# GAT layer and top-2 mixture of experts: diagonal and score addition from VectorE to ScalarE, end of the pipeline reordered

**Trace summary.** How to read it: one execution, slowest core, us unless ns; L and a number is a source line. 1 busy time by engine, 2 the same in 40 slices (tenths; PEclk the granted TensorE clock), 3 DMA queues, 4 the chain that set the end, 5 groups by cost and what they waited for, 6 DMA issues and landing times.

```text
span 882.3 us, 23214 instructions
## 1 busy us (share of the span) xinstructions
PE 799.8 (91%) x6536; PEld 693.7 (79%) x6537; DVE 609.0 (69%) x1695; ACT 372.1 (42%) x744; POOL 490.4 (56%) x491
## 2 busy tenths in 40 slices
PE   7898879788883399999999999999999999999993
PEld 6676667666663299999999899889899998899982
DVE  6899998899888656666656665566575575566652
ACT  3675664575652143333333333333343343333330
POOL 4324888688876745545545355355365454455554
PEclk9998896898755599999999999999999999999997
DMA  6454666565544633323324223233233232233221
GB/s 168 118 163 151 206 192 195 181 195 180 185 140 150 207 104 94 112 71 107 108 79 109 73 85 96 74 97 94 78 102 99 66 114 75 81 105 105 77 66 61
DMA packets 76174, 105.02 MB, mean 119 GB/s; under 512 B 19534, under 2 KB 58574, under 8 KB 76114
## 3 DMA queue, kind: packets, MB, share of 16 engines
q1 hardware_dynamic: 56434, 52.63, 22.5%
q0 software_dynamic: 19104, 50.63, 16.9%
q10 hardware_dynamic: 576, 1.07, 0.3%
HBM read 60.58 MB, written 45.53 MB: 120 GB/s over the span
## 4 chain that ended last, share of the span: by engine, by line
PE 57%; DVE 19%; issue 9%; DMA 8%; POOL 2%; ACT 1%; DVEq 1%; SPq 1%; POOLq 1%; ACTq 0%
PE bank L1472 11%; PE bank L1474 11%; PE bank L1473 11%; PE bank L1499 6%; PE bank L1500 6%; PE bank L1501 5%; DMA xs<-out_dram,yidx 3%; PE bank L1459 3%; DVE wmax L1038 2%; DVE wall L1054 2%; DVE uu L920 2%; DVE stats L873 2%; DVE x1s L923 2%; DMA out_dram<-xs,yidx 1%; DVE stats L867 1%
## 5 line engine op out<-in xcount | busy, mean ns | idle before, releaser
L1472 PE MATMUL bank<-rows,wall 128*128 128x256 f16 (+1 forms) x1136 | 298.9, 268 | 0.9 <-DVE xs L1237 0.9
L1474 PE MATMUL bank<-rows,wall 128*128 128x256 f16 (+1 forms) x1136 | 298.9, 268 | 0.0
L1473 PE MATMUL bank<-rows,wall 128*128 128x256 f16 (+1 forms) x1136 | 298.8, 268 | 0.0
L653 POOL DMA_INDIRECT out_dram<-xs,yidx x128 | 129.7, 1013 | 161.4 <-DVE xs L1260 134.7
L792 ACT ACTIVATE exh<-xs 128x512 f16<-128x512 f32 (+1 forms) x142 | 86.4, 609 | 285.0 <-DVE xs L1237 285.0
L644 POOL DMA_INDIRECT xs<-out_dram,yidx x128 | 137.3, 1073 | 82.6 <-DMA out_dram<-xs,yidx 37.1
L591 POOL DMA_INDIRECT disp<-rows,idx x128 | 134.3, 1049 | 57.4 <-issue 51.0
L1260 DVE SCALAR_TENSOR_TENSOR xs<-bank,gate,xs 128x256 f32<-128x256 f32 (+1 forms) x142 | 65.2, 469 | 121.3 <-DMA xs<-out_dram,yidx 107.1
L1499 PE MATMUL bank<-wall,exh 128*128 x540 | 147.3, 273 | 0.5
L1500 PE MATMUL bank<-wall,exh 128*128 x540 | 147.2, 273 | 0.0
L1501 PE MATMUL bank<-wall,uu 128*128 x540 | 147.2, 273 | 0.0
(11 more groups left out here) (206 smaller groups left out, 1166.0 us busy)
## 6 DMA issues: line engine op xcount, KB each, us to landing
wst<-in_L_ffn_W_dram SPq DMA_DIRECT2D x24, 512.0 KB
x1s<-disp SPq DMA_DIRECT2D x36, 260.0 KB, 2.9
xs<-in_x_dram SPq DMA_DIRECT2D x16, 512.0 KB, 5.0
out_dram<-x1s SPq DMA_DIRECT2D x16, 512.0 KB, 5.4
whs<-disp SPq DMA_DIRECT2D x28, 260.0 KB, 2.9
adjs<-in_adj_dram SPq DMA_DIRECT2D x16, 128.0 KB, 4.9
disp<-rows,idx POOLq DMA_INDIRECT x128, 4.0
xs<-out_dram,yidx POOLq DMA_INDIRECT x128, 2.8
```

Source lines behind the costliest of these rows:

```text
L653: v.indirect_dma_start(out_rows, bass.IndirectOffsetOnAxis(ap=tokens_of(t)[:, j:j + 1], axis=0), yr[t % 2][:, j, :], None, bounds_check=T - 1,
L1472: v.matmul(dst, hi, xh[:, k, :], start=(k == 0), stop=False)
L1473: v.matmul(dst, hi, xl[:, k, :], start=False, stop=False)
L1474: last = v.matmul(dst, lo, xh[:, k, :], start=False, stop=(k == KD - 1))
```

**Starting point.**

| what | value |
|---|---|
| time, median of 3 | 881.78 us |
| the profiled execution | 884.13 us, span 882.3 us |
| busy over the span: PE / DVE / ACT / POOL | 799.8 / 609.0 / 372.1 / 490.4 us |
| stretch 0 to 300 us of the span | first stage |
| share of the chain that ended last: PE, DVE | 57%, 19% |
| DVE on that chain, largest lines | wmax L1038 2%, wall L1054 2%, uu L920 2% |

**Task.**

```python
# x (128, 64, 256), adj (128, 64, 64); 8 experts, hidden 512, top 2
def _L0_gnn_ref(hidden_state, adjacent_matrix, W, a):
    Wh = jnp.einsum('bsi,io->bso', hidden_state, W)
    Wh1 = Wh @ a[:OUT_F, :]
    Wh2 = Wh @ a[OUT_F:, :]
    e = Wh1 + jnp.swapaxes(Wh2, 1, 2)
    e = jax.nn.leaky_relu(e, negative_slope=ALPHA)
    attention = jnp.where(adjacent_matrix > 0.5, e, NEG_INF)
    attention = jax.nn.softmax(attention, axis=1)
    h_prime = jnp.einsum('bst,bto->bso', attention, Wh)
    return jax.nn.elu(h_prime)
...
x = x + _L0_gnn_ref(_layernorm(x), adj, W, a)
# each token goes to the two experts with the largest logits (xt @ Wg + bg);
# their outputs are weighted by a softmax over these two logits
x = x + _L0_ffn_ref(_layernorm(x), Wg, bg, W1, W3, W2)
```

**Patch.** ScalarE makes `diag` in four activations (one for each tile, with the row score as scale) and adds the column scores in four (as bias), where VectorE did each in one instruction; the semaphores count four for each group. In the steps at the end of the first stage, VectorE's three `weights_low` of the last pair move behind the placing of the pair before, TensorE's `ranks` moves behind a transposition, and GpSimd computes the last `rstds` ahead of two dispatches.

```diff
@@ -616,10 +616,15 @@
                         dispatch(last, 1, 2)
                     if last.exists(NG):
                         dispatch(last, 1, 3)
+                    ending = back.known and back.number == NG - 1
                     if new.exists(NG):
                         dispatch(new, 0, 0)
+                    if ending:
+                        rstds(front2, back)
+                    if new.exists(NG):
                         dispatch(new, 0, 1)
-                    rstds(front2, back)
+                    if not ending:
+                        rstds(front2, back)
 
             run_steps(pool, step)
 
@@ -699,12 +704,27 @@
             def projected(g, j):
                 act.wait_ge(wh_done, G * g.number + j + 1)
 
-                after(act, ps_e_read, g.number - 1)
+                after(act, bc_done, g.number - 1)
                 after(act, att_done, G * (g.number - 2) + j + 1)
                 if j == 0:
                     act.wait_ge(rstd_ready, g.number + 1)
                 v.activation(whs[g.slot2][:, j, :], ps_wh[j % 2][:, 0:D + 2], ACT.Copy,
                              scale=rs1[g.slot2][:, j:j + 1]).then_inc(whs_ready, 1)
+
+            def diagonal(g):
+                act.wait_ge(whs_ready, G * (g.number + 1))
+                after(act, bc_done, g.number)
+                for j in range(G):
+                    v.activation(diag[:, j, :], eye64[:], ACT.Copy, scale=whs[g.slot2][:, j, D:D + 1])\
+                        .then_inc(diag_ready, 1)
+
+            def scores(g):
+
+                act.wait_ge(bc_done, g.number + 1)
+                after(act, max_ready, g.number)
+                for j in range(G):
+                    v.activation(ee[:, j, :], ps_e[:, j * S:(j + 1) * S], ACT.Identity,
+                                 bias=whs[g.slot2][:, j, D + 1:D + 2]).then_inc(ps_e_read, 1)
 
             def att_exp(g):
 
@@ -736,6 +756,8 @@
                     attended_exp(back, 1)
                 if k % 2 == 0 and Group(q, k - 4).exists(NG):
                     gate_exp(Group(q, k - 4))
+                if here.exists(NG):
+                    scores(here)
                 if old.exists(NG):
                     x1_turned(old, 0)
                 if front.exists(NG):
@@ -757,6 +779,8 @@
                     norm2(old, 1)
                     norm2(old, 2)
                     norm2(old, 3)
+                if front.exists(NG):
+                    diagonal(front)
                 if scaled_here(k) and here.exists(NG):
                     split_weights(here.pair, 0)
                     split_weights(here.pair, 1)
@@ -872,22 +896,9 @@
                 dve.wait_ge(x1_ready, NH * g.number + j // H + 1)
                 c2.tick(v.bn_stats(stats[:, 1, j, :], x1s[g.slot2][:, j, :]))
 
-            def diagonal(g):
-                dve.wait_ge(whs_ready, G * (g.number + 1))
-                w1c = whs[g.slot2][:, :, D:D + 1].to_broadcast([P, G, S])
-                after(dve, bc_done, g.number)
-                v.tensor_tensor(diag[:], eye64[:].unsqueeze(1).to_broadcast([P, G, S]), w1c, ALU.mult)\
-                    .then_inc(diag_ready, 1)
-
-            def scores(g):
+            def leaky_relu(g):
                 c3.begin(g.number)
-                w2c = whs[g.slot2][:, :, D + 1:D + 2].to_broadcast([P, G, S])
-                dve.wait_ge(bc_done, g.number + 1)
-                v.tensor_tensor(ee[:], ps_e[:, 0:G * S].rearrange("p (j s) -> p j s", j=G), w2c, ALU.add)\
-                    .then_inc(ps_e_read, 1)
-
-            def leaky_relu(g):
-                dve.wait_ge(ps_e_read, g.number + 1)
+                dve.wait_ge(ps_e_read, G * (g.number + 1))
                 c3.tick(v.scalar_tensor_tensor(out=lk[:], in0=ee[:], scalar=SLOPE, in1=ee[:], op0=ALU.mult,
                                                op1=ALU.min))
 
@@ -1068,12 +1079,9 @@
                 after_next, front, here, back = (Group(q, k + i) for i in (2, 1, 0, -1))
                 odd = k % 2 == 1
                 if here.exists(NG):
-                    scores(here)
+                    leaky_relu(here)
                 if after_next.exists(NG):
                     stats1(after_next, 0)
-                if here.exists(NG):
-                    leaky_relu(here)
-                if after_next.exists(NG):
                     stats1(after_next, 1)
                 if here.exists(NG):
                     score_max(here)
@@ -1085,7 +1093,7 @@
                 if k == 1:
                     weights_low(0, 2)
                 ready = Group(q, k - 2)
-                if not odd and ready.exists(NG) and not (ready.known and ready.number == 0):
+                if not odd and ready.exists(NG) and not (ready.known and ready.pair in (0, NPAIR - 1)):
                     weights_low(ready.pair, 2)
                 if here.exists(NG):
                     inverse(here)
@@ -1105,22 +1113,21 @@
                 if scaled_here(k) and here.exists(NG):
                     weights_scale(here.pair)
                 norm_variances(after_next, back)
+                if here.known and here.number == NG:
+                    for m in range(3):
+                        weights_low(NPAIR - 1, m)
+                    inverse_scales()
                 if k == -2:
                     score_columns()
                 if k == -1:
                     weights_max(0)
-                if front.exists(NG):
-                    diagonal(front)
                 if odd and Group(q, k - 3).exists(NG):
                     route(Group(q, k - 3))
-                if scaled_here(k) and here.exists(NG):
+                if scaled_here(k) and here.exists(NG) and not (here.known and here.pair == NPAIR - 1):
                     weights_low(here.pair, 0)
                     weights_low(here.pair, 1)
                 if not odd and k > 0 and here.exists(NG):
                     weights_max(here.pair)
-                if here.known and here.number == NG:
-                    inverse_scales()
-
             run_steps(dve, step)
 
 
@@ -1328,7 +1335,7 @@
             def penalties(g):
 
                 p = g.slot2
-                after(pe, ps_e_read, g.number)
+                after(pe, ps_e_read, G * g.number)
                 if g.slot2 == 1:
 
                     after(pe, ranks_read, Group(g.q, g.slot4 - 5).pair + 1)
@@ -1338,7 +1345,7 @@
                                     adjs[p][:, 2 * j:2 * j + 2, :].rearrange("s b t -> s (b t)"), ident[0:S, 0:S],
                                     start=(j == 0), stop=False, skip_group_check=True)
                 last.then_inc(pen_done, 1)
-                pe.wait_ge(diag_ready, g.number + 1)
+                pe.wait_ge(diag_ready, G * (g.number + 1))
                 v.matmul(ps_e[:, 0:G * S], same_batch[:], diag[:].rearrange("p j s -> p (j s)"),
                          start=False, stop=True, skip_group_check=True).then_inc(bc_done, 1)
 
@@ -1393,7 +1400,7 @@
 
                 pe.wait_ge(sel_ready, g.pair + 1)
 
-                pe.wait_ge(ps_e_read, min(2 * g.pair + 5, NG) if g.known else 2 * g.pair + 5)
+                pe.wait_ge(ps_e_read, G * (min(2 * g.pair + 5, NG) if g.known else 2 * g.pair + 5))
                 n = 2 * G
                 v.matmul(ps_e[:, R0:R0 + n * NE], lower[:], sel[:].rearrange("p j e -> p (j e)"),
                          start=True, stop=False, skip_group_check=True)
@@ -1421,11 +1428,14 @@
                     turn_x1(old, 0)
                 if front.exists(NG):
                     project(front, 1)
-                if k % 2 == 0 and Group(q, k - 4).exists(NG):
+                ending = here.known and here.number == NG
+                if k % 2 == 0 and Group(q, k - 4).exists(NG) and not ending:
                     ranks(Group(q, k - 4))
                 if old.exists(NG):
                     logits(old, 0)
                     turn_x1(old, 1)
+                if ending:
+                    ranks(Group(q, k - 4))
                 if front.exists(NG):
                     project(front, 2)
                     project(front, 3)
```

**Estimate beforehand.** The prediction took VectorE to bound the first stage, with the experts unchanged. From 881.8 us it took 11 us for VectorE's lighter work and 2 us for the stage's end: about 869 us, 863 to 876 in 8 of 10 cases.

**Outcome.** The kernel now needs 0.77% more time.

The changed kernel takes 889.52 us (median of 8 runs, 887.67 to 892.77) against 881.67 us before: 1.0077 times as long, 95% interval 1.0051 to 1.0103. VectorE lost 9.4 us of busy time, ScalarE gained 26.3 us, and the kernel became 0.8% slower. The forecast had been 869 us, between 863 and 876.

A forecast was written before the change was run, and what follows sets the result against it.

The forecast's parts named there:

- VectorE sets the pace (busy 29.67 of 32 us): First stage: VectorE is the limit, busy 29.67 us of a 32 us stretch, against ScalarE 19.62 and GpSimd 25.98.
- The scores will be ready when VectorE wants them: First stage: ScalarE can start both new pieces before VectorE would have reached them, so VectorE should not wait for scores.
- strongest way to a loss: First stage: ScalarE's in-order list delays scores, TensorE's projections slip; net 0.3 us a group, 887 us; slower by over 0.5%: 0.05.
- 13.8 us less work for VectorE, 11 us of it to be seen: First stage: VectorE loses score addition and diagonal, 0.86 us a group over 16 groups; about 11 us remains after new waiting.
- Cost of the activations, at most 2.7 us a group: First stage, ScalarE: eight added activations cost at most 5.4 us per 32 us stretch, in which it idles 12.
- 2 us from the end of the stage: End of first stage: moving weight pieces out of GpSimd's way and the new order gain 2 us.
- The DMA round trip turns 0.4 us a pair into waiting: First stage, VectorE's maximum over the spread weights: a fixed DMA round trip turns 3 us of the saving into waiting.

**Why the prediction was wrong.**

The forecast was 869 us, between 863 and 876; the changed kernel took 889.52 us, and the kernel before 881.67.

The main cause of the measured outcome: with the score addition on ScalarE, TensorE is let through its ranking products early, and the rest of its step comes out differently: it waits again later, ahead of the third projection, and its half clock lasts through the attention and the diagonal product that VectorE needs next. Two runs show from both sides that it hangs on where TensorE is held. The changed kernel with one more wait, which holds TensorE at the ranks as before, took 877.06 us in place of 889.52; the kernel before with only the ranks moved a few products later took 890.41 us in place of 880.04. In both pairs the long half clock goes and comes with the loss: in the steps read it lasts 17 us in the changed kernel and in the kernel with the ranks moved, 7 us in the kernel before and 3.4 us with the added wait, and the mean clock from 30 to 262 us is 0.82 in the two slower kernels against 0.85 and 0.90. How much is due to the clock itself and how much to the later wait is not separated: idle products that filled that wait gave back 6.6 us, the added wait 12.5, of which 1.6 us may be the difference between the two occasions.

**VectorE sets the pace (busy 29.67 of 32 us): the step that failed.** It was true of the kernel before, but the reading stopped at the busy share. TensorE's attention, penalties and product lie on the way from one step's scores to the next, and they had room only because they ran at 2.4 GHz. In one step of the trace before, the product ended at 181.72 us, 2.3 us before VectorE came to the score addition:

```profile
181.02 0.70 PE L1342 MATMUL bank<-diag,same_batch 128*128 128x256 f32 x2
...
184.03 0.41 DVE L886 TENSOR_TENSOR ee<-bank,whs 128x256 f32<-128x256 f32 x1
184.36 0.42 DVE L867 BATCH_NORM_STATS2 stats<-xs 128x6 f32<-128x256 f32 x1
```

At 1.2 GHz the same work takes about twice as long (four attention products 2.08 us for 1.13, penalties 1.97 for 1.10) and is the longer way. The chain that ended last went from 57% on TensorE and 19% on VectorE to 64% and 10%, but that is a weak sign: with the diagonal alone on ScalarE it lay 63% on TensorE in a kernel of 878.41 us.

**The scores will be ready when VectorE wants them: wrong.** VectorE waited 14.2 us for them between 30 and 262 us of the span, about what the move was to save. The prediction's strongest way to a loss was ScalarE's in-order list, which would hold the scores back. That is not what held them: ScalarE waited itself for TensorE's product, 8.4 us in all from 100 to 350 us. The other half of that warning, TensorE's projections slipping, was seen: TensorE's wait for the rows that ScalarE copies rose from 5.2 to 14.1 us between 30 and 262 us. That this way gave 887 us, near the 889.52 measured, is luck as far as it rests on scores queued behind weight splitting and exponentials.

**13.8 us less work for VectorE, 11 us of it to be seen: too large, and hidden.** VectorE's busy time fell by 9.4 us. The prediction added up the lengths of the instructions, but they overlap: the score addition above is 0.41 us long, and the next instruction begins 0.33 us after it. What the move is worth without the loss can be read from VectorE's maximum of the scores, one for each group, in one trace of each kernel. From the fourth maximum to the fifteenth, 11 steps, the kernel with only the new order at the end took 174.6 us, the changed one 182.9 us, and the changed one with the added wait 167.9 us. With the stall back in its place that is 6.6 us saved, where 0.86 us a group, less 0.2 us a group of waiting, had promised 7.3. One trace is a rough measure: the kernel before, with the same code in these steps as the first of the three, took 178.5 us.

Part of the loss lies at the start of the stage. The fourth maximum starts at 59.18 us in the changed kernel, 58.17 with the added wait, and 56.18 with both pieces on VectorE and only the new order at the end. So of the 10.7 us by which the experts start later in the changed kernel than in that one (304.00 against 293.35 us), 3.0 arise before the fourth maximum and 8.3 in the 11 steps. Why the start is slower was not tested. With the added wait 2.0 of the 6.6 us are lost there and 1.2 more after the fifteenth maximum, and the experts start 3.4 us earlier. That is why this kernel is 3 us faster than the kernel before and not 13.

**Cost of the activations, at most 2.7 us a group: held.** They took 335 and 314 ns each and kept ScalarE busy for 1.97 us a group.

**2 us from the end of the stage: neither shown nor excluded.** GpSimd's wait fell from 3.51 to 0.53 us as read from the rows, but the new order alone took 880.09 us against 880.64, an interval of 0.9965 to 1.0026. Behind that wait, in both traces, only the reciprocal roots interrupt GpSimd's dispatches until the experts start, one every 1.28 us; whether this train takes up what VectorE gains there was not tested.

**The DMA round trip turns 0.4 us a pair into waiting: not seen.** The maximum over the spread weights waited 0.1 us in all from 100 to 350 us. With the added wait, where VectorE was faster, it waited 0.4 us once in that stretch.

The Trainium skill, "TensorE: Matmul & The Clock Gate", section "HAM oscillation — how this bites in real kernels", tells of a kernel whose TensorE waits for DMAs between bursts, falls back to the slow clock in the wait and begins each burst cold. The kernel before agrees in the step shown: its clock averaged 0.84 over the 3.11 us at the ranks and 0.52 over the burst behind them. In the changed kernel the order is another, as the clock was at 0.50 from 207.9 us, 0.7 us before the 2.22 us stall began. The Trainium skill's advice there is to keep TensorE warm. Filling the later stall with idle products gave back 6.6 us here, and a longer stall in another place (4.18 us at the ranks) gave 12.5.

**What to carry to other kernels.**

A wait that looks like waste can be harmless where it is, as TensorE's 3.11 us at the ranks was here; before a change removes it, look where the next stall of that engine will be, and what runs at which clock in the microseconds around it. Read slack from durations at either clock level: the product that was off the path at 2.4 GHz was on it at 1.2 GHz. When the engine that seemed to be the limit gets less to do and the time rises, compare the waits and the granted clock step by step before blaming the queue that was lengthened.

**What the runs showed that was not expected.**

A shorter stall went with a longer slow stretch. With 3.11 us at the ranks TensorE's clock was low for about 7 us, and with 4.18 us there for 3.4 us; with 1.03 us at the ranks and 2.22 us ahead of the projection it was low for 17 us, and with 1.44 and 0.60 us for 17 us too. Why was not settled; the runs moved the position and the length of the waits together. Nor is every step of the kernel before like the one shown: its clock was also at 0.50 from 141.8 to 152.0 us and from 234.0 to 261.0 us.

The mean clock says little. Between 30 and 262 us it was 0.85 in the kernel before and 0.86 with the scores alone on ScalarE, in a kernel that took 12 us more. There TensorE's waits in the step from 209 us on (2.65 us for the copied rows and 1.79 us for the attention's input) fell at full clock, and the half clock came after them, for 10 us, on part of the attention, the penalties and the product; how the loss divides between the two was not followed. With idle products in the later stall the mean clock was 0.91, and with the added wait 0.90, but the times were 882.95 and 877.06 us.
